# Fourier-feature turns from stacked bf16 parts, features in place, z tiles in the scan loop, and four batches written out

**Profiler page.** One profiled execution on the slowest core, in us unless ns is written; L12 is line 12 of the kernel. 1 busy time (PEld: TensorE's weight loads), 2 busy tenths in 40 slices (PEclk: granted clock), 3 DMA queues, 4 the chain that ended last, 5 costly groups with the idle time before them and its releaser, 6 DMA issues. The chain is left out here.

```text
span 2683.6 us, 25782 instructions
## 1 busy us (share of the span) xinstructions
PE 2252.3 (84%) x7794; PEld 1110.4 (41%) x7794; DVE 1637.2 (61%) x2300; ACT 1221.2 (46%) x1652; POOL 960.4 (36%) x559
## 2 busy tenths in 40 slices
PE   3999989998999999676888898789987668998883
PEld 2425542554255525532333433243333225664552
DVE  4454335433553452245999999999999991113664
ACT  1682268225832582135455455446554333443442
POOL 0000000000000000015888888867776662112553
PEclk9589958995799679888999899899999999998997
DMA  3000010001000100146997897798889984222444
GB/s 108 1 1 1 32 48 1 1 32 48 1 1 32 32 1 0 59 38 211 278 261 256 301 293 253 255 293 292 275 288 310 326 285 132 83 80 75 123 127 137
DMA packets 156641, 360.19 MB, mean 134 GB/s; under 512 B 46150, under 2 KB 74697, under 8 KB 155418
## 3 DMA queue, kind: packets, MB, share of 16 engines
q1 hardware_dynamic: 144474, 327.70, 38.3%
q0 software_dynamic: 12032, 30.82, 3.9%
HBM read 325.51 MB, written 37.12 MB: 135 GB/s over the span
## 5 line engine op out<-in xcount | busy, mean ns | idle before, releaser
L983 POOL TENSOR_TENSOR late<-late,rows 128x1024 f32<-128x1024 f32 x256 | 610.4, 2387 | 203.8 <-DVE late L1425 189.9
L1425 DVE TENSOR_TENSOR_SCAN late<-m_Q,late 128x1024 f32<-128x1024 f32 x256 | 586.2, 2290 | 37.4 <-ACT m_Q L1149 7.9
L1566 PE MATMUL m_Q<-late,ident_m 128*128 128x512 f32 x1024 | 502.7, 619 | 107.0 <-POOL late L983 107.0
L1149 ACT ACTIVATE m_Q<-late,acol 128x1024 f32<-128x1024 f32 x256 | 286.2, 1118 | 469.8 <-DVE late L1425 467.1
L247 POOL TENSOR_TENSOR aT<-kr 128x1024 f32<-128x1024 f32 x8 | 15.2, 1905 | 1025.5 <-ACT kr L463 1025.5
L1566 PEld LDWEIGHTS m_Q<-late,ident_m 128*128 128x128 f32 x1024 | 191.5, 197 | 397.1 <-issue 207.6
L1418 DVE TENSOR_TENSOR late<-m_Q,rows 128x1024 f32<-128x1024 f32 x256 | 307.3, 1200 | 4.4 <-DMA rows<-bc_s 3.0
L355 DVE SCALAR_TENSOR_TENSOR rr<-turns,work 128x1024 f32<-128x1024 f32 x128 | 156.2, 1220 | 197.8 <-ACT turns L445 197.8
L445 ACT ACTIVATE turns<-work,rnd 128x1024 f32<-128x1024 f32 x128 | 142.1, 1110 | 139.2 <-PE work L554 97.5
L1303 ACT ACTIVATE late<-m_Q,e_b1c 128x128 f32<-128x128 f32 x312 | 88.9, 368 | 214.3 <-PE m_Q L1632 193.7
L1644 PE MATMUL m_Q<-rows,late 128*128 x624 | 159.3, 399 | 17.5 <-issue 8.9
(11 more groups left out here) (226 smaller groups left out, 3415.0 us busy)
## 6 DMA issues: line engine op xcount, KB each, us to landing
rows<-bc_s SPq DMA_DIRECT2D x512, 512.0 KB, 5.4
r_s<-late SPq DMA_DIRECT2D x39, 256.0 KB
xin<-in_x SPq DMA_DIRECT2D x4, 1024.0 KB, 7.6
xres<-in_x SPq DMA_DIRECT2D x4, 1024.0 KB, 7.2
mx_s<-s SPq DMA_DIRECT2D x4, 1024.0 KB, 4.7
xn_s<-xh SPq DMA_DIRECT2D x4, 1024.0 KB, 5.0
xn1T_s<-kr SPq DMA_DIRECT2D x4, 1024.0 KB, 5.0
early<-xn1T_s SPq DMA_DIRECT2D x4, 1024.0 KB, 7.5
```

What stands on the lines that cost most here:

```text
L983: nc.gpsimd.tensor_tensor(pr[:, n % NH, :], h[:, n % NH, :], cb[:, n % NCB, :], ALU.mult).then_inc(pr_ok, 1)
L1149: A(dA[:, :], dt[:, (b * KI + m) % 2, :], ACT.Exp, scale=acol[:, m, i % NS:i % NS + 1]).then_inc(dA_ok, 1)
L1425: v_.tensor_tensor_scan(h[:, n % NH, :], dA[:, :], dB[:, n % 2, :], 0.0, ALU.mult, ALU.add).then_inc(h_ok, 1)
L1566: ins = mm(half(Y, c), ident[:, :], half(pr[:, n % NH, :], c), start=False, stop=(n % NS == NS - 1), skip_group_check=True)
```

**Starting point.**

| what | value |
|---|---|
| time, median of 3 runs (lowest to highest) | 2691.65 us (2678.22 to 2694.37) |
| profiled execution, its own time | 2685.38 us |
| its span | 2683.6 us |
| busy share PE, DVE, ACT, POOL | 84%, 61%, 46%, 36% |
| mean granted TensorE clock | 0.89 |
| bytes moved by DMA | 360.19 MB, mean 134 GB/s |

**Computes.**

```python
xn = layernorm(x)                                   # x: 4 x 1024 x 256, fp32
# first stage: Fourier-feature attention (16 heads of 16), feed-forward, gated mix
x2 = layernorm(xn) * ln1_g + ln1_b
q, k, v = x2 @ wq + bq, x2 @ wk + bk, x2 @ wv + bv  # by heads: b l h d
p = einsum('blhd,dm->blhm', q or k, proj) / 4       # proj: 16 x 128, the same for all heads
feat = concat([cos(p), sin(p)]) / sqrt(128)         # 256 features of each token and head
kv = einsum('blhm,blhd->bhmd', feat_k, v)
attn = einsum('blhm,bhmd->blhd', feat_q, kv) @ wo + bo
s = xn + attn; s = s + relu(layernorm(s) @ w1 + b1) @ w2 + b2
g = silu(sigmoid(xr @ W_r) * (square(relu(xk @ W_k)) @ W_v))   # xr, xk mix neighbouring tokens of xn
x1 = x + s * g
# second stage: selective scan of 512 channels and 16 states, then a layer of 8 experts
xi, z = split(layernorm(x1) @ W_in.T)
u = silu(conv(xi)); h = h * exp(dt * A) + dt * u * B; y = (sum(h * C) + u * D_skip) * silu(z)
out = x1 + (y @ W_out.T) * silu(experts(layernorm(x1)))
```

**Change tried.** Each of q and k (fp32, 128 channels at a time) is cut into three bf16 parts, high, middle and low: ScalarE writes the high part, VectorE the remainder, ScalarE the middle, GpSimd the low one. SyncE writes the parts to DRAM by head (`st_s`) and reads them back as `stack`: 16 channels of each of 8 products of parts on 128 partitions, against a projection cut in the same way (`projS`). A turn is then one bf16 matmul over 128 rows for each head where it was an fp32 matmul over the 32 rows of a pair of heads. The remainder and its absolute value are written into the feature buffers `fs` and `fc`, now three deep, and the sines are taken in place. The query steps go over the two halves of the tokens in the inner order, and the attention sums alternate between two PSUM banks. The mix of neighbouring tokens moves from ahead of a batch into its key steps, and v is copied by ScalarE. The loops over the four batches become Python loops on every engine. In the second stage the z tiles of batch 0 move from `FIRST` into the first 11 scan steps, with their silu.

```diff
 PRE = (
     [("xt", c) for c in range(NC_)] + [("x2", c) for c in range(NC_)]
-    + [("q", m) for m in range(KD)] + [("k", m) for m in range(KD)] + [("v", i) for i in range(2)]
+    + [("k", m) for m in range(KD)] + [("v", i) for i in range(2)] + [("q", m) for m in range(KD)]
 )
+SPLIT = [("k", 0), ("k", 1), ("q", 0), ("q", 1)]
+STACK = ((0, 48), (48, 48), (96, 32))
...
+                def parts_out(b, q):
+                    sp.wait_ge(lo_ok, b * 4 + q + 1)
+                    for hd in range(8):
+                        sp.dma_start(g["st_s"][q, hd].rearrange("s c t -> c s t"), parts[DH * hd:DH * hd + DH, q % 2, :, :]).then_inc(part_out, 16)
+
+                def unit_in(b, u):
+
+                    if u == 0:
+                        sp.wait_ge(part_out, (b * 4 + 1) * 128)
+                    elif u >= 2:
+                        sp.wait_ge(rr_ok, b * 32 + 4 * (u - 2) + 4)
+                    heads = g["st_s"][u // 2, u % 2 * 4:u % 2 * 4 + 4].rearrange("h s c t -> (s c) h t")
+                    for p, n in STACK:
+                        sp.dma_start(stack[p:p + n, u % 2, :, :], heads[0:n]).then_inc(st_in[u % 2], 16)
...
                 def batch(b, last):
 
+                    sp.wait_ge(part_out, (b * 4 + 4) * 128)
                     sp.dma_start(xres[:, :, :], tokens(g["x"][b])).then_inc(xres_in, 16)
...
+                    for u in range(2, 8):
+                        unit_in(b, u)
                     sp.wait_ge(x1_ok, b + 1)
                     sp.dma_start(tokens(g["mx_s"][bass.ds(b * L, L), D:2 * D]), s1[:, :, :]).then_inc(stored, 16)
+                    if not last:
+                        parts_out(b + 1, 0)
+                        unit_in(b + 1, 0)
+                        unit_in(b + 1, 1)
+                        parts_out(b + 1, 1)
...
-                with sp.Fori(0, B - 1) as b:
-                    batch(b, False)
-                batch(B - 1, True)
...
+                for b in range(B):
+                    batch(b, b == B - 1)
...
+                def low(b):
+                    for q in range(4):
+                        pool.wait_ge(mid_ok, b * 4 + q + 1)
+                        nc.gpsimd.tensor_tensor(parts[:, q % 2, 2, :], fc[:, q % 3, :], parts[:, q % 2, 1, :], ALU.subtract).then_inc(lo_ok, 1)
...
+                def remainder(b, q):
+
+                    name, m = SPLIT[q]
+                    wait_full(dv, b, name, m)
+                    dv.wait_ge(hi_ok, b * 4 + q + 1)
+                    if q == 3:
+                        dv.wait_ge(lo_ok, b * 4 + 1)
+                    v_.scalar_tensor_tensor(fc[:, q % 3, :], slot(name, m)[:, :], cols[:, "qk".index(name), m:m + 1], parts[:, q % 2, 0, :],
+                                            ALU.add, ALU.subtract).then_inc(r1_ok, 1)
...
-                        if s >= 2:
-                            dv.wait_ge(feat_ok, b * 64 + 2 * (s - 1))
-                        v_.scalar_tensor_tensor(rr[:, s % 2, :], turns[:, :], ROUND, slot(*job)[:, :],
+                        if s == 0:
+                            dv.wait_ge(lo_ok, b * 4 + 4)
+                        v_.scalar_tensor_tensor(fs[:, s % 3, :], fs[:, s % 3, :], ROUND, slot(*job)[:, :],
                                                 ALU.subtract, ALU.subtract).then_inc(rr_ok, 1)
                         dv.wait_ge(rr_ok, b * 32 + s + 1)
-                        v_.tensor_scalar(ra[:, s % 2, :].bitcast(I32), rr[:, s % 2, :].bitcast(I32), 0x7FFFFFFF, None, ALU.bitwise_and).then_inc(ra_ok, 1)
-                        if s >= 21 and s % 4 == 1:
-                            evac_attention(b, (s - 21) // 4)
+                        v_.tensor_scalar(fc[:, s % 3, :].bitcast(I32), fs[:, s % 3, :].bitcast(I32), 0x7FFFFFFF, None, ALU.bitwise_and).then_inc(ra_ok, 1)
+                        if 4 <= s < 4 + 4 * KD:
+                            mix(b, link, s - 4)
+                        if s in (23, 25, 31):
+                            evac_attention(b, (23, 25, 31).index(s))
                     evac_attention(b, 3)
...
+                    if not last:
+                        remainder(b + 1, 0)
+                        remainder(b + 1, 1)
                     layer_norm_stats(v_, link, s1)
                     normalise(v_, xh, s1, xh_ok)
                     if not last:
-                        mix(b + 1, link)
-                        values(b + 1)
+                        remainder(b + 1, 2)
+                        remainder(b + 1, 3)
...
+                        A(parts[:, q % 2, 0, :], slot(name, m)[:, :], ACT.Identity, bias=cols[:, "qk".index(name), m:m + 1]).then_inc(hi_ok, 1)
...
+                        A(parts[:, q % 2, 1, :], fc[:, q % 3, :], ACT.Identity).then_inc(mid_ok, 1)
...
-                        if s:
-                            ac.wait_ge(rr_ok, b * 32 + s)
-                        A(turns[:, :], slot(*job)[:, :], ACT.Identity, bias=rnd[:, :]).then_inc(turns_ok, 1)
+                        if s >= 3:
+                            ac.wait_ge(feat_used, b * 32 + s - 2)
+                        A(fs[:, s % 3, :], slot(*job)[:, :], ACT.Identity, bias=rnd[:, :]).then_inc(turns_ok, 1)
...
-                        A(fs[:, s % 2, :], rr[:, s % 2, :], ACT.Sin, scale=-TURN).then_inc(feat_ok, 1)
                         ac.wait_ge(ra_ok, b * 32 + s + 1)
-                        A(fc[:, s % 2, :], ra[:, s % 2, :], ACT.Sin, scale=-TURN, bias=halfpi[:, :]).then_inc(feat_ok, 1)
+                        A(fs[:, s % 3, :], fs[:, s % 3, :], ACT.Sin, scale=-TURN).then_inc(feat_ok, 1)
+                        A(fc[:, s % 3, :], fc[:, s % 3, :], ACT.Sin, scale=-TURN, bias=halfpi[:, :]).then_inc(feat_ok, 1)
...
                         for tt in range(2):
-                            for i in range(2):
-                                r = 32 * (2 * j + i)
+                            for hd in range(4):
+                                i, e = divmod(hd, 2)
                                 t = 2 * tp + tt
-                                ins = mm(slot("kf", s)[:, i * CH + tt * 2 * M:i * CH + (tt + 1) * 2 * M],
-                                         kT[r:r + 32, mt, t * P:(t + 1) * P], proj[r:r + 32, :, :].rearrange("p e m -> p (e m)"),
-                                         start=True, stop=True)
+                                at = i * CH + tt * 2 * M + e * M
+                                ins = mm(slot("kf", s)[:, at:at + M], stack[:, u % 2, hd, t * P:(t + 1) * P], projS[:, :], start=True, stop=True)
...
-                            ins = mm(slot("qf", s)[:, i * CH:(i + 1) * CH], proj[r:r + 32, e, :], qT[r:r + 32, mt, c * CH:(c + 1) * CH],
+                            ins = mm(slot("qf", s)[:, i * CH:(i + 1) * CH], projS[:, :], stack[:, u % 2, 2 * i + e, c * CH:(c + 1) * CH],
                                      start=True, stop=True)
...
-                        if s % 4 == 0 and q:
-                            pe.wait_ge(at_ok, b * 4 + q)
+                        if s in (8, 10):
+                            pe.wait_ge(at_ok, b * 4 + (s - 6) // 2)
...
-                                ins = mm(atp[32 * a:32 * a + 32, :], kv[:, mt * 4 + a, e, cs, :], f[:, s % 2, i * CH:(i + 1) * CH],
+                                ins = mm(sums[1 - c][32 * a:32 * a + 32, :], kv[:, mt * 4 + a, e, cs, :], f[:, (s + 16) % 3, i * CH:(i + 1) * CH],
...
-                with pe.Fori(0, B - 1) as b:
-                    batch(b, False)
-                batch(B - 1, True)
+                for b in range(B):
+                    batch(b, b == B - 1)
...
 FIRST = ([("x", 0, c) for c in range(NC_)] + [("x", 1, c) for c in range(NC_)]
-         + [(k, m, c) for m in range(2) for k in ("conv", "z") for c in range(NC_)]
-         + [(k, m, c) for k in ("x", "conv", "z") for m in range(2, KI) for c in range(NC_)]
+         + [("conv", m, c) for m in range(2) for c in range(NC_)]
+         + [(k, m, c) for k in ("x", "conv") for m in range(2, KI) for c in range(NC_)]
          + [("bc", 0, c) for c in range(NC_)] + [("dt", 0, c) for c in range(NC_)])
...
+FILL0 = {
+    (0, 0): ("z", 0, 0, 0), (0, 1): ("z", 0, 1, 0), (0, 5): ("z", 1, 0, 0), (0, 6): ("z", 1, 1, 0),
+    (0, 7): ("z", 2, 0, 0), (0, 8): ("z", 2, 1, 0), (0, 9): ("z", 3, 0, 0), (0, 10): ("z", 3, 1, 0),
+}
...
-                        if b < 2 and i % 2:
-                            enter((b * STEPS + i) // 2)
+                        if b in (1, 2) and i % 2:
+                            enter(((b - 1) * STEPS + i) // 2)
```

More of the change, by code:

```diff
@@ L75, in phase_a @@
         gate_w = sb("gate_w", [P, KD, E])
-        proj = sb("proj", [P, 2, M])
+        prj = sb("prj", [P, M])
+        prl = sb("prl", [P, M])
+        prs = sb("prs", [P, 3, M], BF16)
+        projS = sb("projS", [P, M], BF16)
         cols = sb("cols", [P, 8, KD])
@@ L100, in phase_a @@
         qkh = sb("qkh", [P, MF, CH])
-        qT = qkh[:, 0:4, :].rearrange("p (m c) t -> p m (c t)", m=KD)
-        kT = qkh[:, 4:8, :].rearrange("p (m c) t -> p m (c t)", m=KD)
```

(154 more changed lines are left out.)

54 lines of the change are left out of this document (30 added, 24 removed).

**Estimate beforehand.** The prediction took TensorE to hold ScalarE up in the first stage's feature steps. It summed 90 + 19 + 8 - 8 = 109 us, from 2691.65 to about 2583 us, range 2525 to 2645.

**Outcome.** The kernel now needs 2.5% less time.

The changed kernel takes 2619.53 us (median, 2617.42 to 2623.51) where the kernel before takes 2690.06 us: a ratio of 0.9746 (95% interval 0.9712 to 0.9781), 70 us less. The profiled execution has a span of 2615.9 us, 67.7 us shorter than before, at a mean granted clock of 0.927 (before 0.89).

What follows compares the result with a forecast made beforehand.

Steps and rivals of the forecast that it cites:

- the feature steps: First stage, 128 feature steps: bf16 turns, features in place and two attention-sum banks give ScalarE back 90 us of idle time.
- the pauses at the loop's end: End of a batch iteration: written-out batches remove TensorE's 6.4 us pause, three times, 19 us.
- the front of the second stage: Four z tiles, 3.60 us each, leave it: 14.4 us, of which 8 counted because the last convolution's tile remains.
- the detour of the parts through DRAM: Splitting and moving the parts, mostly under other matmuls but open in the first batch: costs 8 us.
- 65% of the 139.2 us: Share of ScalarE's idle time ahead of the rounding counted as won back, since sums to next turns stays a loop: 90 us.
- below ScalarE's time in the key steps even at half clock: Key steps: the new one-pass bf16 turns put TensorE below ScalarE's own work even at half clock.
- The size of the new matmuls: Turns of a key step: cost bounded by zero and the old 2.08 us, about half taken.
- The strongest slower way: Query steps keep 0.50 clock, costing 77 us; late parts lose 30 more, against 50 gain: about 2749 us; slower by over 1% 0.04.

**Why the prediction was right in direction and range, and where its sum missed.**

It forecast 2583 us within 2525 to 2645; the kernel takes 2619.53 us. The gain is 70 us where 109 were summed. In the two traces, which differ by 67.7 us, the feature steps gave 87 us (90 summed), the pauses at the loop's end 13 (19) and the front of the second stage 12 (8); the detour of the parts through DRAM, with whatever else changed between the batches, cost 37 (8), and 7 us were lost in the scan and behind it, which the sum did not have.

**The main cause of the gain: TensorE no longer holds ScalarE up in the feature steps.** The prediction said that bf16 turns on 128 rows would take TensorE off the path and give 90 us back. The feature steps of the four batches went from 499.7 to 412.7 us, 87 us less (126.7 to 105.3 in the first batch), and ScalarE's idle time ahead of the rounding within these steps from 90.9 to 7.2 us. With features in place, three buffers and two banks alone, the fp32 turns kept, the kernel gained only 12 us, its feature steps 14, and its key steps stayed at a clock of 0.50 with TensorE always busy. So most of the 87 us comes from the new turns; the new turns without the new buffers were not run.

**The 90 us agree in part by luck.** The prediction took 65% of the 139.2 us that ScalarE stands idle ahead of the rounding, as if TensorE held it up in the feature steps all that time. But four of these waits stand ahead of a batch's first rounding, where ScalarE waits for the end of the work between batches. Three of them in the kernel before:

```profile
79.11 1.11 ACT L445 ACTIVATE turns<-work,rnd 128x1024 f32<-128x1024 f32 x1 [10.71 <-PE work L554]
...
352.59 1.11 ACT L445 ACTIVATE turns<-work,rnd 128x1024 f32<-128x1024 f32 x1 [13.98 <-PE work L554]
...
892.90 1.11 ACT L445 ACTIVATE turns<-work,rnd 128x1024 f32<-128x1024 f32 x1 [9.56 <-PE work L554]
```

They come to 48.3 us and leave 90.9 in the steps, and of those not 65% but 92% came back. The base was too large and the share too small, and the two errors offset each other.

**What the prediction did not see: the clock rises.** It took TensorE to be below ScalarE's time in the key steps even at half clock, and named a clock that stays at 0.50 in the query steps as the danger. The first nearly held: with as many turn matmuls of as many columns, but over 32 rows (which leaves out most of the products of parts), the key steps ran at 0.50 with ScalarE busy 9.3 to 9.4 of 10 us, and took 204 us in the four batches against 252 in the kernel before and 196 in the changed one. In the changed kernel, however, the clock rose to 1.00 for much of the key steps, though TensorE was busy only 5.91 of 10 us there, against 10.00 of 10 before at 0.50. With 32 rows the kernel took 22.5 us more, 18 of them in the feature steps: 8 in the key steps and 10 in the query steps, whose first ones still ran at 0.50. So about a fifth of the 87 us needs the turns on all rows, with the higher clock that came with them. The two levels are those of the Trainium skill, "TensorE: Matmul & The Clock Gate", Part 1: the HAM clock gate (1.2 and 2.4 GHz); the trace agrees, with 0.50 and 1.00 in these windows.

**The size of the new matmuls was about right.** About half of 2.08 us was assumed for the turns of a key step; they take 1.03 us at the low clock and 0.62 us at the high one. The Trainium skill, "TensorE: Matmul & The Clock Gate" (Wait — 56ns, not 53.3ns?), has 106.7 and 55.6 ns from start to start of back-to-back matmuls of 128 columns; eight of them make an estimate of 0.85 and 0.44 us, and the measured rows lie 0.18 us above both.

**The term that was mis-sized: moving the parts.** The prediction charged 8 us for splitting q and k into parts and moving these through DRAM, in the first batch alone, and called the rest hidden under other matmuls. The first batch cost 9.4 us. But in every batch, the three others too, the second query half had to wait for a parts buffer whose stores SyncE had issued behind six reads. ScalarE waited 10.13 us for them in the first batch and 9.08 in the second, where TensorE paused 10.73 us ahead of the gate matmuls (1.37 before), which then took 8.5 us at a clock of 0.50 (6.5 before). The three stretches from an output projection to the next batch's features grew from 437.0 to 451.7 us, though they had just lost 13 us of pauses: about 9 us a batch. With the same stores issued ahead of the reads, and nothing else but their semaphore changed, the kernel took 2589.58 us, 30 us less, and the wait was gone; 8 us came back in the first batch and 20 in the three stretches. That is most of the 39 us between the forecast gain and the measured one. With this order the first batch started 1.4 us later than in the kernel before and the three stretches cost some 7 us, together about the 8 that were charged; no run parts these 7 us from the moved mix of tokens and the copy of v by ScalarE.

Around the second batch's start the stores themselves are quick, 2.4 us from issue to landing as a median, yet ScalarE went on 7.5 us after the last of the late ones was issued, at 321.47 us, with reads ahead of them that took 6.9 us (384 KB) and 8.1 us (256 KB), again as medians. The Trainium skill, "DMA: Bandwidth & Descriptors" (Two DMAs through the same engine are not ordered), says that descriptors start in order within one queue of one DMA engine. This fits a store that stands behind reads; no run parted the late issue (4.7 us) from the slower landing.

**The written-out batches: the pause was real, but there were two of them, and the gain was covered.** 19 us were counted for three pauses of 6.4 us. The group of the key turns in the kernel before has 12.9 us of such pauses in all, 6.38 and 6.56 us; ahead of the last batch TensorE waits 0.76 us:

```profile
L554 PE MATMUL work<-proj,qkh 32*128 32x256 f32 x512 | 129.8, 663 | 15.0 <-issue 12.9 <-DVE v L328 1.3 <-DVE lg L398 0.8
```

So the term was 13 us and not 19. In the kernel before, writing out the batches alone gave 21 us; 13 us lie between the batches in its trace, and no cause is shown for the rest, so the nearness to 19 is in part chance. In the changed kernel the pause went from 6.38 to 0.32 us too, and the wait for the stores used the time up.

**The z tiles: gain under-counted.** 8 of the 14.4 us that the four tiles take were counted. Putting the tiles back ahead of the scan lengthened the front of the second stage from 90.9 to 105.5 us; over seven traces, four with the tiles ahead of the scan and three with them in it, the two ways differ by 14 us. TensorE does wait 5.78 us for GpSimd in the shorter front, as the prediction thought it would, but with z ahead of the scan small waits between the tiles come to about as much: 6.4 us, against 7.3 us with the wait for GpSimd. For the rest, 3.6 us in the scan and 3.0 us behind it, the scatter between kernels that differ in nothing there is as large; no cause is shown.

**The strongest slower way** needed the 0.50 clock through the query steps, and parts that come late in each batch for 30 us more. The query steps ran at 1.00 from 164 to 174 us, with ScalarE busy 10.00 of 10 us. The 30 us did come, not through parts that were late to be read but through the buffer that their stores freed late.

**What to carry to other kernels.**

When a buffer goes through a store, a read back and a reuse, the order of issue on the one queue can decide when it is reused, as it did here (about 9 us a batch): put first the store that frees the buffer, then the reads that are needed later. A pause that is removed shows as a gain only if nothing waits behind it; change each part alone to see what it was worth. Cost a detour through DRAM once for each time round, not only for the first time when it is open.

**What the hardware showed that was not expected.**

- The granted clock was 0.50 with TensorE busy 10.00 of 10 us in key steps with fp32 turns over 32 rows, and 1.00 with TensorE busy 5.91 of 10 us in key steps with bf16 turns over 128 rows. With bf16 turns over 32 rows it was 0.50 again, at 9.27 of 10 us. Between the last two only the rows of the turns differ; what the clock looks at these runs don't show.
- The same 512 turn matmuls of 128 columns took 253 ns each on average over 128 rows and 306 ns over 32 rows. At a clock of 0.50 the eight of a key step take 1.03 us either way, so the fuller matmul was the faster one through the clock.
